# Attention and expert FFN: the router's logits made by GpSimd and VectorE, and the ranks a batch later

### Which function is being tuned?

```python
x = x + _L0_xattn_ref(_layernorm(x), ctx_1024, wq, wk, wv, wo, bo)   # 32 batches, 100 rows of 128; context 1444 x 128; 16 heads
x = x + _L0_ffn_ref(_layernorm(x), centroids, ln_g, ln_b, W1, b1, W2, b2)
# in the FFN, for every row (t = 3200 rows, E = 8 experts, D = 128, F = 512):
logits = x @ centroids.T
assign = argmax(logits, axis=-1)             # the first of equals
xn = layernorm(x) * ln_g[assign] + ln_b[assign]
y = relu(xn @ W1[assign] + b1[assign]) @ W2[assign] + b2[assign]
out = x + y
```

### Which lines change?

Repeated centroids (100 x 8 x 128) are loaded in place of the transposed ones. GpSimd multiplies the normalized rows by them ahead of its other work on the rows. VectorE sums the products and makes the choice in the next batch (b handles the rows of b - 2), around the copy of the third values; the ranks follow in the same batch in slot 9, where the row transpose was, and the store a batch later as well. The transpose, the logits' matmul and the transpose's copy are gone. The last two batches choose at their end. In the diff, Chain links VectorE's dependent operations by a semaphore.

```diff
-JOBS = ["K0", "OT", "OX", "V2", "O", "K1", "V0", "R0", "K2", "V1", "R1", "Q", "R2"]
+JOBS = ["K0", "OT", "OX", "V2", "O", "K1", "V0", "R2", "K2", "V1", "Q"]
-        cent_s = sb("cent_s", [D, E])
+        cent_s = sb("cent_s", [N, E, D])
+        y_cent, logit = sb("y_cent", [N, E, D]), sb("logit", [N, E])
...
             # gpsimd, add_rows
                 pool.wait_ge(row_stored[par], before * 16 + 16)
+                nc.gpsimd.tensor_tensor(y_cent[:, :, :], y_s[:, :].unsqueeze(1).to_broadcast([N, E, D]), cent_s[:, :, :], ALU.mult)\
+                    .then_inc(y_multiplied, 1)
                 nc.gpsimd.tensor_tensor(rows[par][:, D:2 * D], x1_s[:, :], y_s[:, :], ALU.add).then_inc(z_done, 1)
...
-                if rows_before is not None:
-                    store_rows(b - 1, b - 1, other)
+                if stores:
+                    store_rows(b - 2, b - 2, 1 - other)
...
             # vector
-            def take_yT(n):
-                dve.wait_ge(aux_ps, n + 1)
-                nc.vector.tensor_copy(yT[:, :], ps[:, AUX_BANK, 0:N]).then_inc(aux_free, 1)
+            def add_products(b, link):
+                dve.wait_ge(y_multiplied, b + 1)
+                link(nc.vector.tensor_reduce(logit[:, :], y_cent[:, :, :], AX.X, ALU.add))
...
                     take_xT(job(b, "T", kind))
+                if placed:
+                    add_products(b - 2, clink)
                 take_values(b, 2, job(b, "V2", kind))
+                if placed:
+                    choose(clink)
                 if previous:
                     rlink = residual(b - 1, b - 1, job(b, "O", kind))
...
-                if previous:
-                    take_yT(job(b, "R0", kind))
+                if placed:
+                    slink = place_rows(b - 2, job(b, "R2", kind))
+                    pick_rows(par, slink)
...
-                if previous:
-                    choose(b - 1, rlink, job(b, "R1", kind))
                 if queries:
                     split_queries(b + 2, par, job(b, "Q", kind))
-                if previous:
-                    place_rows(rlink, job(b, "R2", kind))
+                if kind in ("late", "last"):
+                    add_products(b - 1, rlink)
+                    choose(rlink)
+                if kind == "last":
+                    slink = place_rows(b - 1, job(b, "R4", kind))
                 copy_out(b)
...
             # tensor
-            def rowsT(b, n):
-                pe.wait_ge(aux_free, n)
-                pe.wait_ge(r_norm, b + 1)
-                nc.tensor.transpose(ps[:, AUX_BANK, 0:N], y_s[:, :], ident_s[0:N, 0:N]).then_inc(aux_ps, 1)
-
-            def logits(n):
-
-                pe.wait_ge(aux_free, n)
-                nc.tensor.matmul(ps[0:N, AUX_BANK, 0:E], yT[:, :], cent_s[:, :], start=True, stop=True).then_inc(aux_ps, 1)
```

More of the change, by code:

```diff
@@ L74 @@
 O_BANK, AUX_BANK = 6, 7
-JOBS = ["K0", "OT", "OX", "V2", "O", "K1", "V0", "R0", "K2", "V1", "R1", "Q", "R2"]
-SLOT = {"K0": 0, "OT": 2, "OX": 3, "T": 3, "V2": 4, "O": 5, "K1": 6, "V0": 8, "R0": 9, "K2": 10, "V1": 12, "R1": 13,
-        "Q": 14, "R2": 15}
+JOBS = ["K0", "OT", "OX", "V2", "O", "K1", "V0", "R2", "K2", "V1", "Q"]
+SLOT = {"K0": 0, "OT": 2, "OX": 3, "T": 3, "V2": 4, "O": 5, "K1": 6, "V0": 8, "R2": 9, "K2": 10, "V1": 12, "Q": 14,
+        "R3": 0, "R4": 15}
 EARLY_BANK = {"K0": 0, "K1": 1, "K2": 2, "V0": 3, "V1": 4}
@@ L88 @@
     "first": ["K0", "T", "V2", "K1", "V0", "K2", "V1", "Q"],
+    "second": [n for n in JOBS if n != "R2"],
     "middle": JOBS,
     "late": [n for n in JOBS if n != "Q"],
-    "last": [n for n in JOBS if n[0] in "OR" or n == "V2"],
-    "after": ["OT", "OX", "O", "R0", "R1", "R2"],
-    "again": ["T", "Q", "O", "R0", "R1", "R2"],
+    "last": ["R3", "OT", "OX", "V2", "O", "R4"],
+    "after": ["OT", "OX", "O", "R2"],
+    "again": ["T", "Q", "O", "R2"],
 }
 FIRST_JOB, BASE = {}, 0
-for _kind, _batches in (("before", 1), ("first", 1), ("middle", B - 3), ("late", 1), ("last", 1),
+for _kind, _batches in (("before", 1), ("first", 1), ("second", 1), ("middle", B - 4), ("late", 1), ("last", 1),
                         ("after", 1), ("again", B)):
@@ L104, in job @@
     if kind == "middle":
-        return (b - 1) * len(JOBS) + at
+        return (b - 2) * len(JOBS) + at
     if kind == "again":
@@ L124, with build @@
 ARENA = 22116
-def build(nc, x, ctxT, wqT, wkT, wvT, woT, bo, centT, pack, w2, b2, ident, rank, headmask, lower, ids, first_row,
+def build(nc, x, ctxT, wqT, wkT, wvT, woT, bo, cent, pack, w2, b2, ident, rank, headmask, lower, ids, first_row,
           prefix, tile_row, pad_row, out):
@@ L163, in build @@
         y_stats, y_mv, y_var, y_rstd = (sb(n, [N, w]) for n, w in (("y_stats", 6), ("y_mv", 2), ("y_var", 1), ("y_rstd", 1)))
-        x1_s, y_s, yT = sb("x1_s", [N, D]), sb("y_s", [N, D]), sb("yT", [D, N])
+        x1_s, y_s = sb("x1_s", [N, D]), sb("y_s", [N, D])
+        y_cent, logit = sb("y_cent", [N, E, D]), sb("logit", [N, E])
         lmax, lfirst, slot_f = (sb(n, [N, 1]) for n in ("lmax", "lfirst", "slot_f"))
@@ L233, in build @@
                   ("wq", wq_s[:, :], wqT), ("wv", wv_s[:, :], wvT), ("bo", bo_s[:, :], bo),
-                  ("wo", wo_s[:, :], woT), ("cent", cent_s[:, :], centT), ("lower", lower_s[:, :, :], lower),
+                  ("wo", wo_s[:, :], woT), ("cent", cent_s[:, :, :], cent), ("lower", lower_s[:, :, :], lower),
                   ("rank", rank_s[:, :], rank), ("run", run[:, :], first_row),
@@ L259, in build @@
         o_copied, o_steps = sems("o_copied o_steps")
-        r_chain, r_var_in, r_std, r_norm, r_hot, r_slot, r_id, p_chain, rp_chain = sems(
-            "r_chain r_var_in r_std r_norm r_hot r_slot r_id p_chain rp_chain")
-        y_var_in, y_std, yp_chain, z_done, r_row = sems("y_var_in y_std yp_chain z_done r_row")
+        r_chain, slot_chain, r_var_in, r_std, r_norm, r_hot, r_slot, r_id, p_chain, rp_chain = sems(
+            "r_chain slot_chain r_var_in r_std r_norm r_hot r_slot r_id p_chain rp_chain")
+        y_var_in, y_std, yp_chain, z_done, r_row, y_multiplied = sems("y_var_in y_std yp_chain z_done r_row y_multiplied")
         s_cleared, s_steps, s_checked, b_col, ok_ps, b_ok, flag_ready = sems(
@@ L275, in build, with __init__, count @@
         f_T_ps, f_T, f_h_ps, f_hid, f_y_ps, f_half, f_o_done = sems("f_T_ps f_T f_h_ps f_hid f_y_ps f_half f_o_done")
-        X_STEPS, R_STEPS, Q_STEPS, O_STEPS = 2, 8, 2, 3
+        X_STEPS, R_STEPS, Q_STEPS, O_STEPS, S_STEPS = 2, 7, 2, 3, 3
         block = stack.enter_context(nc.Block())
         class Chain:
-            def __init__(self, eng, s, i, per):
-                self.eng, self.s, self.i, self.per, self.n = eng, s, i, per, 0
-            def __call__(self, ins):
+            def __init__(self, eng, s, i, per, done=0):
+                self.eng, self.s, self.i, self.per, self.n = eng, s, i, per, done
+            def count(self, ins):
                 self.n += 1
@@ L289, in __call__, with meet @@
                 ins.then_inc(self.s, 1)
+            def meet(self):
                 self.eng.wait_ge(self.s, self.i * self.per + self.n)
+            def __call__(self, ins):
+                self.count(ins)
+                self.meet()
         @block.gpsimd
@@ L358, in store_rows, with batch @@
                                              rows[par][:, :], None).then_inc(row_stored[par], 16)
-            def batch(b, other, rows_before, ahead):
+            def batch(b, other, rows_before, ahead, stores=True):
                 last_part(b + 1, other, 0)
@@ L379, in _ @@
             query_norm(2)
-            batch(0, 1, None, True)
-            for name in ("ids", "pad"):
+            batch(0, 1, None, True, False)
+            for name in ("ids", "pad", "cent"):
                 pool.wait_ge(loaded[name], 16)
@@ L386, in _ @@
                                     pad_s[k * P // 2:(k + 1) * P // 2, :]).then_inc(row_stored[k], 16)
-            with pool.Fori(0, B // 2 - 2) as i:
-                batch(i * 2 + 1, 0, i, True)
+            batch(1, 0, 0, True, False)
+            with pool.Fori(0, B // 2 - 3) as i:
                 batch(i * 2 + 2, 1, i, True)
+                batch(i * 2 + 3, 0, i + 1, True)
+            batch(B - 4, 1, B // 2 - 3, True)
             batch(B - 3, 0, B // 2 - 2, False)
@@ L393, in _ @@
             check_sums(B - 2)
+            store_rows(B - 3, B - 3, 1)
             row_norm(B - 2)
@@ L501, in _ @@
             batch(0, 1, "first")
+            batch(1, 0, "second")
             with sp.Fori(0, B // 2 - 3) as i:
-                batch(i * 2 + 1, 0, "middle")
                 batch(i * 2 + 2, 1, "middle")
-            batch(B - 5, 0, "middle")
+                batch(i * 2 + 3, 0, "middle")
             batch(B - 4, 1, "middle", False)
@@ L783, in y_norm, with choose @@
                                         ALU.subtract, ALU.mult).then_inc(r_row, 1)
-            def take_yT(n):
-                dve.wait_ge(aux_ps, n + 1)
```

(76 more changed lines are left out.)

### Where does the old version spend its time?

One profiled execution on the slowest core, in us unless ns is written; L12 is line 12 of the kernel. 1 busy time (PEld: TensorE's weight loads), 2 busy tenths in 40 slices (PEclk: granted clock), 3 DMA queues, 4 the chain that ended last, 5 costly groups with the idle time before them and its releaser, 6 DMA issues.

```text
span 888.0 us, 38737 instructions
## 1 busy us (share of the span) xinstructions
PE 838.4 (94%) x14337; PEld 558.4 (63%) x14338; DVE 534.7 (60%) x1669; ACT 610.1 (69%) x642; POOL 279.3 (31%) x492
## 2 busy tenths in 40 slices
PE   4999999999999999999999999999999999974995
PEld 3556666666666666666666666666666666644995
DVE  6446666666666666666666666666666666534543
ACT  1767777777777777777777777777777777751653
POOL 3222233332233323223333223332322333212543
PEclk8999999999999999999999999999999999985998
DMA  7546666665566665566666566666556666784772
GB/s 171 118 122 149 134 152 143 152 144 134 135 150 150 142 138 134 138 138 152 143 152 142 135 135 150 147 146 138 134 137 141 151 142 150 191 201 129 217 229 88
DMA packets 146029, 130.78 MB, mean 147 GB/s; under 512 B 67072, under 2 KB 131659, under 8 KB 145994
## 3 DMA queue, kind: packets, MB, share of 16 engines
q1 hardware_dynamic: 141330, 124.71, 59.9%
q0 software_dynamic: 3136, 5.08, 2.2%
q10 hardware_dynamic: 1528, 0.56, 0.3%
HBM read 41.24 MB, written 8.68 MB: 56 GB/s over the span
## 4 chain that ended last, share of the span: by engine, by line
PE 73%; DVE 12%; issue 8%; DMA 3%; SPq 2%; DVEq 1%; ACT 1%; POOL 0%; ACTq 0%; POOLq 0%
PE ps L1207 22%; PE ps L1168 16%; PE ps L1098 10%; PE ps L1117 8%; PE ps L1356 3%; PE ps L1370 3%; DVE arena L689 3%; PE ps L1131 2%; DMA arena<-arena 2%; PE ps L1124 2%; PE ps L1109 1%; DVE arena L696 1%; DVE arena L710 1%; SPq L456 1%; DVE y_stats L773 1%
## 5 line engine op out<-in xcount | busy, mean ns | idle before, releaser
L567 ACT ACTIVATE arena<-ps 128x1200 f32<-128x1200 f32 x512 | 571.8, 1169 | 214.0 <-PE ps L1168 213.9
L1207 PE MATMUL ps<-arena 128*17 128x200 f32 x6144 | 312.0, 336 | 0.0
L1207 PEld LDWEIGHTS ps<-arena 128*17 128x17 f32 x6144 | 154.5, 97 | 143.9 <-issue 79.5
L1168 PE MATMUL ps<-arena 64*128 64x100 bf16 x6144 | 194.0, 206 | 7.0 <-DMA arena<-arena 5.5
L1168 PEld LDWEIGHTS ps<-arena 64*128 64x128 bf16 x6144 | 154.9, 94 | 54.4 <-issue 25.7
L313 POOL TENSOR_TENSOR arena<-arena 128x512 bf16<-128x512 f32 (+1 forms) x96 | 108.5, 1130 | 111.3 <-DVE arena L696 111.2
L680 DVE CAST arena<-ps 128x512 bf16<-128x512 f32 (+1 forms) x96 | 63.3, 659 | 88.1 <-PE ps L1098 86.5
L1117 PE MATMUL ps<-wv_s,arena 128*128 128x128 f32 (+1 forms) x768 | 116.2, 291 | 0.0
L1098 PE MATMUL ps<-arena,wk_s 128*128 128x512 f32 (+1 forms) x192 | 105.6, 633 | 5.3 <-DMA arena<-in_ctxT 5.3
L710 DVE COPY arena<-ps 128x512 f32<-128x512 f32 (+1 forms) x96 | 62.1, 647 | 66.6 <-PE ps L1117 59.5
L1117 PEld LDWEIGHTS ps<-wv_s,arena 128*128 128x128 f32 (+1 forms) x768 | 92.0, 187 | 11.9 <-issue 0.3
(11 more groups left out here) (115 smaller groups left out, 628.3 us busy)
## 6 DMA issues: line engine op xcount, KB each, us to landing
arena<-arena SPq DMA_DIRECT2D x192, 192.0 KB, 3.7
arena<-arena SPq DMA_DIRECT2D x192, 169.0 KB
arena<-in_ctxT SPq DMA_DIRECT2D x64, 256.0 KB, 3.5
arena<-arena SPq DMA_DIRECT2D x380, 25.0 KB, 1.9
arena<-in_pack SPq DMA_DIRECT2D x32, 259.0 KB, 3.2
arena<-in_ctxT SPq DMA_DIRECT2D x32, 210.0 KB, 2.5
arena<-y_dram SPq DMA_DIRECT2D x32, 128.5 KB, 3.0
y_dram<-pad_s SPq DMA_DIRECT2D x8, 385.5 KB
```

Of the source, the lines that this page charges most:

```text
L567: nc.scalar.activation(probs[u % PSLOTS], ps[:, r:r + UB, 0:4 * N], ACT.Exp, scale=SCALE)\
L1168: return nc.tensor.matmul(ps[:, bank, c * N:(c + 1) * N], ks[t // HT][rows, j, t % HT * P:(t % HT + 1) * P], qs[t // HT][rows, j, :], star ...
L1207: last = nc.tensor.matmul(ps[q:q + VW, O_BANK, c:c + 2 * N], va[:, t, p, :], probs[u % PSLOTS][:, k, i * 2 * N:(i + 1) * 2 * N], start=(t ...
```

### How fast was the old version?

| | |
|---|---|
| median of 3 runs | 888.76 us (886.91 to 889.01) |
| profiled execution | 889.87 us, span 888.0 us |
| busy share | PE 94%, ACT 69%, DVE 60%, POOL 31% |
| chain that ended last | PE 73%, DVE 12%, issue 8%, DMA 3% |
| a batch in mid-span (row transpose to row transpose) | 402.00 to 425.93, 23.93 us |
| VectorE idle before the third values (L710) in that batch | 1.50 us |
| residual (L757) in that batch | starts at 420.14, 0.29 us |
| GpSimd's add of 100x128 (L341) and subtraction of 128x420 (L313) | mean 462 ns and 1020 ns |
| sum over 64 elements of one row (L957) | 207 ns |
| tail: last row norm y_s (L770), last indirect store but one (L357), choice's first operation (L793) | start at 798.66 (0.34 us), 799.72 (1.06 us), 800.55 |

### Faster or slower?

Change in run time: +1.3%.

The change made the kernel slower: 900.67 us median (897.29 to 902.69) against 888.88 us, ratio 1.0133, 95% interval 1.0112 to 1.0154. The forecast was 886.5 us, between 879 and 895. The profiled executions are 898.73 us (span 896.9) and 889.87 us (span 888.0): the 8.9 us between these two spans can be followed in the traces.

The account below looks back on a forecast made before the run. TensorE was taken to set the pace in most batches, VectorE in part: 0.58 - 0.05 - 0.32, about 0.2 us a batch, gives 6 us over 30 batches; less the tail's 3.6, about 2.4 us remain: 886.5 us, between 879 and 895.

Parts of the forecast that it names:

- the transpose (0.31 us): TensorE, each batch: removing the row transpose takes 0.31 us off the batch's chain of waits.
- the ranks take the transpose's place: TensorE, after the same wait as the transpose: 0.05 us a batch allowed for a start that is not pipelined.
- The logits' pair: TensorE, each batch: removing the logits' pair of matmuls takes 0.27 us off.
- The choice: VectorE, between the third values' release and the residual: five operations, 1.09 us, delay the second keys; 0.32 us a batch.
- The multiply: GpSimd, 100x1024: about 2.1 us, off the batch's path, in time GpSimd has before its next key part.
- the sum: VectorE, over 1024 elements: about 1.2 us, fitting into its 1.5 us idle before the third values.
- the tail: After the last row norm: multiply waits for GpSimd's earlier store, choice starts near 804.2 instead of 800.55; loses 3.6 us.
- The other way that the prediction named: Multiply holds up VectorE's copies or GpSimd's square roots, second keys to values' release +0.3 us a batch; 895 us; slower 0.28.

Follow-up runs that it names:

- two edits that gain alone: Against the changed kernel: sum moved ahead of the first keys' split with choice in the sum's old place (893.02 us); ranks back in slot 15 (879.85 us).

### Why was the prediction wrong?

**Main cause.** A batch became 0.2 us longer (24.06 to 24.26 us) instead of 0.2 us shorter, because the ranks were moved from a place in the batch where TensorE would otherwise wait for ScalarE into one where TensorE and VectorE set the pace. With the ranks put back behind the queries, the place between the first values and the third keys left empty, and the multiply, the sum and all removals kept, the kernel took 879.85 us instead of 900.67. The second cause is the choice ahead of the residual, 0.2 us a batch: with its old place given back too, the kernel took 873.65 us, 1.8% less than before the change (ratio 0.9824, 0.9804 to 0.9845).

**The step that failed: the matmuls removed were summed as if a batch were the sum of TensorE's work.** The prediction took the transpose (0.31 us) and the logits (0.27 us) off the batch and let the ranks take the transpose's place for 0.05 us more. That counts their leaving slot 15, behind the queries, as a gain of their full 0.45 us, to pay for them in slot 9, between the first values and the third keys. It gave nothing: from the queries to the first keys TensorE took 2.73 us before and 2.74 after. With the pair of matmuls made a second time there it took 2.74 us as well, and the kernel 899.97 us. What takes the ranks' time there is ScalarE. Before the change it ran two exponentials and then waited 0.42 us for TensorE, as its timeline shows (start us, us, line, operation, [idle before and what ended it]):

```profile
408.79 2.23 ACT L567 ACTIVATE arena<-ps 128x1200 f32<-128x1200 f32 x2 [0.96 <-PE ps L1168]
411.44 2.24 ACT L567 ACTIVATE arena<-ps 128x1200 f32<-128x1200 f32 x2 [0.42 <-PE ps L1168]
```

After the change it runs four back to back:

```profile
409.01 4.45 ACT L580 ACTIVATE arena<-ps 128x1200 f32<-128x1200 f32 x4 [0.69 <-PE ps L1186]
```

Two exponentials take 2.23 us, so the second of the four ends at 411.24. The second half of TensorE's next scores starts at 411.30, and the first keys behind it at 411.76: ScalarE sets that time. With the ranks in between, TensorE's own work (queries 0.40, values 1.14, ranks 0.45, scores 0.74 us, from start to start before the change) comes to 2.73 us, the same. So the ranks just filled what TensorE would else have waited. The trace before the change held a sign of this: its two exponentials end at 411.02, and the same 0.06 and 0.46 us behind that give 411.54, where the first keys started at 411.53. So hardly anything was left to gain there. In slots 8 to 10, where values, ranks and keys follow each other closely, no such wait stood ready to take the ranks in.

**In slot 9 the ranks cost more than the transpose.** From the first values to the third keys TensorE took 3.40 us with the transpose, 3.65 with the ranks, 2.90 with nothing. The wait for the values' bank (0.20 us before, 0.24 after) stayed, as the prediction had it; it ended 2.50 and 2.54 us behind the first values' start, and the kernel with the empty slot shows none, with the third keys 2.90 us behind. So the transpose had cost 0.50 us, more than its 0.31, and the ranks cost 0.75. The difference of 0.25 us stands against 0.45 + 0.05 - 0.31 = 0.19 in the prediction's sum.

**The logits' pair** gave its 0.27 us, as forecast. **The choice** delayed the second keys by 0.22 us (forecast 0.32): the mechanism was right, and moving the sum and the choice ahead of the third values alone brought the kernel from 900.67 to 893.02 us.

The batch's account is then +0.25 - 0.27 + 0.01 + 0.22, about 0.2 us more, where the prediction had 0.2 us less. The mean batch went from 24.06 to 24.26 us. Of the 0.42 us between forecast and measurement, 0.46 are the gain in slot 15 that did not come and 0.06 slot 9; the choice took 0.10 off.

**The multiply, the sum and the tail were right.** The multiply took 2.36 us (2.1 forecast) and the sum 1.21 us (1.2). In the batches neither is on the path: the kernel with the ranks and the choice back in their old places has both, and its mean batch of 23.29 us is 0.77 us shorter than before the change, about the transpose's 0.50 and the logits' 0.27. The other way that the prediction named, the multiply holding up the stretch from the second keys to the release of the first values' bank by 0.3 us a batch, did not come: in the batches shown that stretch took 5.28 us before and 5.31 after. The Trainium skill, "SBUF — State Buffer", section "Who interferes with whom", says that a VectorE instruction with two SBUF inputs contends with a GpSimd instruction that reads SBUF, and calls the ports that they share an exclusive lock. The trace agrees: the groups of instructions before and after (busy us, mean ns) have one such operation slower,

```profile
L810 DVE TENSOR_TENSOR picked<-place,onehot 100x8 f32<-100x8 f32 x32 | 5.0, 156 | 0.0
```

```profile
L823 DVE TENSOR_TENSOR picked<-place,onehot 100x8 f32<-100x8 f32 x32 | 11.5, 359 | 1.0
```

and in the batch shown it ends at 403.63, with the multiply's end at 403.61. With the ranks back behind the queries, where no multiply runs beside it, it took 160 ns. The third keys are only there at 404.40, so that these 0.2 us cost nothing. In the tail the choice starts 5.82 us behind the start of the last row norm, where it started 1.89 us behind it, 3.9 us later against 3.6 forecast; from the row norm to the last rows' places (the last of VectorE's operations for them) the tail takes 3.8 us more.

**What the traces leave open.** The batches up to the 28th lose 5.0 us and the tail up to the last rows' places 3.8 us of the 8.9 us between the two profiled spans. The rest nearly cancels: the first residual came 2.0 us earlier (in the five other kernels that keep the change's loads 1.0 to 3.1 us earlier than in the one profile before), the last batches added 0.2 us, and the expert stage took 1.9 us longer. In that stage, from 8.3 to 14.3 us behind the last rows' places, TensorE's granted clock was 0.50, its lower level of 1.2 GHz, in both kernels, and TensorE was busy 5.25 of the six microseconds before and 4.74 after. In the next six it averaged 0.98 before, nearly all at the upper level of 2.4 GHz, and 0.73 after, with TensorE busy throughout in both. What made it rise later was not isolated. The medians lie 11.8 us apart, 2.9 us more than the profiled spans, and the traces do not show where.

The Trainium skill, "Perfetto Trace Analysis", section "Identifying the Most-Contended Engine", advises optimizing the engine with the highest occupancy first (for TensorE it would have the headroom judged by other measures than matmul time), and its next section, "Optimization Strategy", adds that this engine can change over time between regimes of a kernel. The trace agrees with the second, within a single batch: over the span TensorE was busy 94% and ScalarE 69% before the change, and yet between the queries and the first keys (409.02 to 411.76 after it) ScalarE was busy for all of the 2.74 us and TensorE for 2.54.

### What carries over to other kernels?

Before a job is moved or removed, find which engine sets the pace at its place in the loop: the distance between two fixed points of TensorE's timeline, with and without the job, prices it, and the same 0.45 us cost 0.75 us in one slot and nothing in another. Put side jobs where the busy engine would wait for another anyway. An operation put ahead of the release of a shared buffer can cost the whole pipeline, also on an engine that is far from busy: VectorE was busy 63% of the span, and the choice's 1.08 us cost 0.22 us of every batch.

### What did the runs show that was not expected?

A job in a slot between two larger ones cost more than its own time: 0.50 us for 0.31 us of transpose, 0.75 us for 0.45 us of ranks. Most of the excess is the wait for its buffer, 0.20 and 0.24 us. And two edits that gain alone, 7.7 and 20.8 us against the change, gave 902.77 us together, since the sum then stood between the end of VectorE's other work and the split of the first keys: TensorE waited 29.5 us for that split, in 28 waits. With the sum left in its place both gains came: 873.65 us, 27.0 us less than with the change.
